# Layer-1 attention reordered, eight gather buffers in the experts of layers 1 and 2, and a layer-3 operand read moved behind the maxima

**Profile.** The page is one execution under the profiler, slowest core; times in us unless marked ns, Lnnn a source line. Parts: engine busy times, 40 slices in busy tenths (PEclk is TensorE's granted clock), DMA queues, the critical chain, the costliest instruction groups (busy, mean ns, idle before and its releaser), DMA issues. The chain is left out here.

```text
span 2867.1 us, 45613 instructions
## 1 busy us (share of the span) xinstructions
PE 2200.6 (77%) x13241; PEld 1646.1 (57%) x13242; DVE 1743.5 (61%) x4336; ACT 1074.8 (37%) x2668; POOL 832.6 (29%) x757
## 2 busy tenths in 40 slices
PE   4988968967376732475999941775999899989999
PEld 3874547847364730364455521664888555547877
DVE  5556965663477348851366668824556677855555
ACT  1653316641044101253444412452333266663332
POOL 2544525437413741375100010773000122200000
PEclk9998969975597556798999975997999899999999
DMA  4110001166605667256222264563000323310000
GB/s 156 38 56 11 1 32 39 36 217 130 177 5 186 134 176 145 58 117 138 61 61 59 60 156 65 111 120 85 1 0 0 85 62 88 93 35 5 7 7 12
DMA packets 283973, 216.96 MB, mean 76 GB/s; under 512 B 103140, under 2 KB 254481, under 8 KB 280753
## 3 DMA queue, kind: packets, MB, share of 16 engines
q1 hardware_dynamic: 249648, 181.06, 23.4%
q0 software_dynamic: 34176, 34.09, 7.3%
HBM read 148.95 MB, written 65.17 MB: 75 GB/s over the span
## 5 line engine op out<-in xcount | busy, mean ns | idle before, releaser
L162 POOL TENSOR_TENSOR fields<-ln_t,power 128x4 f32<-128x4 f32 x96 | 98.3, 1055 | 374.0 <-DVE ln_t L155 373.9
L3368 DVE TENSOR_REDUCE s_mx<-s_sa 128x2 f32<-128x512 f32 x256 | 166.0, 686 | 48.4 <-PE s_sa L3518 47.0
L3448 ACT ACTIVATE s_e<-s_sc 128x512 f32<-128x512 f32 x256 | 149.2, 600 | 93.5 <-PE s_sc L3537 90.7
L3114 PE MATMUL s_z<-s_t,s_mix_h 128*128 128x256 f32 x768 | 171.3, 379 | 0.0
L2019 POOL DMA_INDIRECT acc_dram<-s_yo,s_to_i x96 | 152.4, 1588 | 45.3 <-issue 28.3
L2007 POOL DMA_INDIRECT s_xg<-rows_dram,s_from_i x96 | 94.5, 984 | 222.7 <-DVE s_to_i L2140 194.7
L3114 PEld LDWEIGHTS s_z<-s_t,s_mix_h 128*128 128x128 f32 x768 | 145.8, 190 | 20.6 <-issue 1.0
L2324 PE MATMUL s_hu<-s_xgt,s_w 128*128 128x128 f32 x768 | 117.1, 298 | 7.5 <-issue 6.1
L191 PE MATMUL s_tp<-ident,xn 128*128 128x128 f32 x192 | 39.8, 344 | 107.6 <-DVE xn L181 106.0
L573 DVE SCALAR_TENSOR_TENSOR s_hs<-s_ha,s_b,s_sg 128x128 f32<-128x128 f32 x312 | 87.9, 345 | 52.6 <-ACT s_sg L627 25.2
L3164 PE MATMUL s_z<-xnt,s_wt_w 128*128 128x512 f32 x256 | 118.0, 616 | 1.5 <-ACT xnt L197 1.5
(11 more groups left out here) (548 smaller groups left out, 5923.9 us busy)
## 6 DMA issues: line engine op xcount, KB each, us to landing
s_w<-in_L_ffn_W_dram SPq DMA_DIRECT2D x96, 256.0 KB
s_share<-share_dram SPq DMA_DIRECT2D x32, 512.0 KB, 6.0
acc_dram<-s_zero SPq DMA_DIRECT2D x24, 512.0 KB, 6.1
acc_dram<-fields SPq DMA_DIRECT2D x4, 2048.0 KB, 11.5
fields<-acc_dram SPq DMA_DIRECT2D x16, 512.0 KB, 5.9
table_dram<-s_table_rows SPq DMA_DIRECT2D x2, 3136.0 KB, 10.0
s_wg<-in_L_ffn_w_gate_dram SPq DMA_DIRECT2D x64, 96.0 KB
s_wu<-in_L_ffn_w_up_dram SPq DMA_DIRECT2D x64, 96.0 KB
```

What stands on the lines that cost most here:

```text
L162: pool.tensor_tensor(core.rstd[:, tiles], core.ln_t[:, 2, tiles], core.power[:, 0:CT], ALU.pow).then_inc(s.scale_ready.sem, 1)
L3114: last = pe.matmul(bank(n)[:, o, :], weights[:, f, o * P:(o + 1) * P], src[:, f, :], start=f == 0, stop=f == HALF - 1)
L3368: dve.tensor_reduce(mx[:, i, t, 2 * pairs:2 * pairs + 2], sa[:, n % 2, :, :], AX.X, ALU.max).then_inc(max_done.sem, 1)
L3448: act.activation(e[:, n % RING, :, :], sc[:, n % 2, :, :], ACT.Exp).then_inc(exp_done.sem, 1)
```

**Starting point.**

- median of 3 runs: 2866.97 us (2863.68 to 2868.86)
- the profiled execution: 2868.79 us, span 2867.1 us
- PE busy: 2200.6 us, 77%
- DVE busy: 1743.5 us, 61%
- ACT busy: 1074.8 us, 37%
- POOL busy: 832.6 us, 29%
- layer-1 scatters (L1267), 64 in two stages: 101.7 us busy, 30.0 us idle before them
- layer-1 gathers (L1256), 64: 63.0 us busy, 36.9 us idle before them
- layer-2 scatters (L2019), 96 in two stages: 152.4 us busy, 45.3 us idle before them
- layer-2 gathers (L2007), 96: 94.5 us busy, 222.7 us idle before them

**Computes.**

```python
# layer 1, attention: softmax of q over features, of k over the tokens of a batch
q = softmax(xn @ Wq, axis=-1); k = softmax(xn @ Wk, axis=-2); v = xn @ Wv
ctx = einsum('bnd,bne->bde', k, v) * scale
x = x + (einsum('bnd,bde->bne', q, ctx) / 128) @ Wo + bo

# layer 1, experts (runs twice): 64 experts, 8 a token, at most 64 tokens an expert
h = silu(xb @ w_gate[e]) * (xb @ w_up[e]);  y = h @ w_down[e]   # plus a shared expert
x = x + 0.5 * (sum over a token's experts of weight * y)

# layer 2, experts (runs twice): 48 experts, each takes its 128 best tokens
xg = xn[top_k(logits.T, 128)]
h = gelu(xg @ W1[e] + b1[e]);  y = h @ W2[e] + b2[e]
x = x + 0.5 * (scatter-add of y * softmax weight)

# layer 3, attention: 16 heads of 8 features, ordinary softmax over 256 keys
attn = softmax(q @ k.T / sqrt(8));  x = x + (attn @ v) @ W_o.T
```

**Change tried.** The gather rings of the layer-1 and layer-2 experts get eight buffers (AHEAD) where they had four, with eight semaphores; weights and outputs keep their rings of four. In layer 2 the gathers of experts 32 to 39 are issued in two groups of four, before the scatters of experts 30 and 31, and the second list's exponentials and turning follow expert 31. In layer-1 attention the value projection moves behind the context product, the turning of the chunk after next moves before the output product, VectorE normalises three chunks ahead, and the bias is added in the mixing step and no longer to x in a pass of its own. In layer-3 attention the read of the next chunk's second operands is issued after the placing of this chunk's maxima. The diff, with the renamed indices left out where they only follow from this:

```diff
@@ -102,7 +102,7 @@
         def sb(name, shape, dt=F32):
             return ctx.enter_context(nc.sbuf_tensor(name, shape, dt))
 
-        self.pool_dmas = [Signal(ctx.enter_context(nc.semaphore(f"pool_dma{n}")), 0) for n in range(6)]
+        self.pool_dmas = [Signal(ctx.enter_context(nc.semaphore(f"pool_dma{n}")), 0) for n in range(10)]
         self.fields = sb("fields", [P, TILES, D + 8])
         self.x = self.fields[:, :, 0:D]
         self.sums = self.fields[:, :, D:D + 6]
...
@@ -1251,25 +1252,25 @@
                 pool.wait_ge(shared_stored[q].sem, 16 * (CHUNKS // SHARED))
 
             def gather(n):
-                if n >= RING:
-                    pool.wait_ge(y_kept.sem, y_kept.past(n - RING))
-                pool.indirect_dma_start(xg[:, n % RING, :], None, table,
-                                        bass.IndirectOffsetOnAxis(ap=from_i[:, n:n + 1], axis=0)).then_inc(xg_loaded[n % RING].sem, 16)
-
-            for n in range(RING):
+                if n >= AHEAD:
+                    pool.wait_ge(y_kept.sem, y_kept.past(n - AHEAD))
+                pool.indirect_dma_start(xg[:, n % AHEAD, :], None, table,
+                                        bass.IndirectOffsetOnAxis(ap=from_i[:, n:n + 1], axis=0)).then_inc(xg_loaded[n % AHEAD].sem, 16)
+
+            for n in range(AHEAD):
                 gather(n)
             for n in range(PAIRS):
                 pool.wait_ge(y_kept.sem, y_kept.past(n))
-                if n + RING < PAIRS and n > 0:
-                    gather(n + RING)
+                if n + AHEAD < PAIRS and n > 0:
+                    gather(n + AHEAD)
                 if n > 1:
                     pool.wait_ge(added[n % 2].sem, 16 * (n // 2))
                 pool.indirect_dma_start(sums, bass.IndirectOffsetOnAxis(ap=to_i[:, n:n + 1], axis=0),
                                         yo[:, n % RING, :], None, compute_op=ALU.add).then_inc(added[n % 2].sem, 16)
                 if n == 0:
-                    gather(RING)
-            for q in range(RING):
-                pool.wait_ge(xg_loaded[q].sem, 16 * (PAIRS // RING))
+                    gather(AHEAD)
+            for q in range(AHEAD):
+                pool.wait_ge(xg_loaded[q].sem, 16 * (PAIRS // AHEAD))
             for u in range(2):
                 pool.wait_ge(added[u].sem, 16 * PAIRS // 2)
             s.reset_pool_dmas(pool)
...
@@ -1403,28 +1404,28 @@
 
             def keep(n, q, ring):
                 dve.wait_ge(y_done.sem, y_done.past(n))
-                if q < 2 and ring is not None:
-                    dve.wait_ge(added[q].sem, ring * 32 - 16)
-                elif ring is not None:
-                    dve.wait_ge(added[q % 2].sem, ring * 32)
+                if ring is not None:
+                    dve.wait_ge(added[q % 2].sem, ring * (8 * AHEAD) + 16 * ((q - RING) // 2 + 1))
+                elif q >= RING:
+                    dve.wait_ge(added[q % 2].sem, 16 * ((q - RING) // 2 + 1))
                 e = D + n
                 for b in range(2):
                     lanes = slice(b * CAP, (b + 1) * CAP)
-                    last = dve.tensor_scalar(yo[lanes, q, :], ly[lanes, q % 2, 0:P], xg[lanes, q, bass.ds(e + b * PAIRS, 1)],
+                    last = dve.tensor_scalar(yo[lanes, q % RING, :], ly[lanes, q % 2, 0:P], xg[lanes, q, bass.ds(e + b * PAIRS, 1)],
                                              xg[lanes, q, D + EXPERTS:D + EXPERTS + 1], ALU.mult, ALU.mult)
...
@@ -1663,12 +1664,14 @@
 
         @block.vector
         def _(dve):
-            def maxima(c, u):
+            def maxima(c):
                 dve.wait_ge(projected.sem, projected.past(3 * c))
                 dve.tensor_reduce(kmax[:, :], kp[:, :, :].rearrange("p (b t) n -> p b (t n)", b=BATCHES), AX.X, ALU.max,
                                   negate=True).then_inc(max_ready.sem, 1)
                 dve.wait_ge(projected.sem, projected.past(3 * c + 1))
                 dve.tensor_reduce(qmax[:, :], qp[:, :, :], AX.X, ALU.max, negate=True).then_inc(max_ready.sem, 1)
+
+            def keep_v(c, u):
                 dve.wait_ge(projected.sem, projected.past(3 * c + 2))
                 dve.tensor_copy(vs[:, u, :, :], vp[:, :, :]).then_inc(v_kept.sem, 1)
 
@@ -1682,26 +1685,27 @@
             ln_scales_dve(dve, core, s)
             ln_dve(dve, core, s, 0, 0)
             ln_dve(dve, core, s, 1, 1)
-            maxima(0, 0)
+            maxima(0)
+            keep_v(0, 0)
+            ln_dve(dve, core, s, 2, 0)
             invert(0, 0)
             dve.wait_ge(w_loaded.sem, 80)
 
-            def body(c, u, ahead=2):
+            def body(c, u, ahead=3):
                 if ahead > 0:
-                    maxima(c + 1, 1 - u)
+                    maxima(c + 1)
                 dve.wait_ge(ctx_done.sem, ctx_done.past(c))
                 dve.tensor_copy(ctxt[:, :, :], cm[:, 0, :, :]).then_inc(ctx_kept.sem, 1)
+                if ahead > 0:
+                    keep_v(c + 1, 1 - u)
                 dve.wait_ge(mix_done.sem, mix_done.past(c))
                 for b in range(BATCHES):
-                    last = dve.tensor_scalar(mix[:, b, :], cm[:, 1, b, :], ksum[:, u, b:b + 1], None, ALU.mult)
+                    last = dve.scalar_tensor_tensor(mix[:, b, :], cm[:, 1, b, :], ksum[:, u, b:b + 1], bias[:, :], ALU.mult, ALU.add)
                 last.then_inc(mix_kept.sem, 1)
+                if ahead > 2:
+                    ln_dve(dve, core, s, c + 3, 1 - u)
                 if ahead > 0:
                     invert(c + 1, 1 - u)
-                if ahead > 1:
-                    ln_dve(dve, core, s, c + 2, u)
-                xs = rows(core.x, c * CT, CT)
-                dve.tensor_tensor(xs, xs, bias[:, :].unsqueeze(1).to_broadcast([P, CT, P]), ALU.add)
-                dve.drain()
                 dve.wait_ge(y_done.sem, y_done.past(c))
                 for j in range(CT):
                     xj = core.x[:, bass.ds(c * CT + j, 1), :]
@@ -1710,9 +1714,9 @@
                 dve.drain()
                 new_sums_dve(dve, core, c)
 
-            each_pair(dve, 0, CHUNKS - 2, body)
-            body(CHUNKS - 2, 0, 1)
-            body(CHUNKS - 1, 1, 0)
+            each_pair(dve, 0, CHUNKS - 4, body)
+            for c in range(CHUNKS - 4, CHUNKS):
+                body(c, c % 2, CHUNKS - 1 - c)
 
         @block.scalar
         def _(act):
@@ -1760,6 +1764,8 @@
                     last = pe.matmul(qp[:, j, :], core.xnt[:, u, j * P:(j + 1) * P], wm["Wq"][:, :],
                                      start=True, stop=True)
                 last.then_inc(projected.sem, 1)
+
+            def project_v(c, u):
                 pe.wait_ge(v_kept.sem, v_kept.past(c - 1))
                 pe.wait_ge(x_added.sem, x_added.past(c - 2))
                 for j in range(CT):
@@ -1770,6 +1776,7 @@
             ln_pe(pe, core, s, 0, 0)
             pe.wait_ge(w_loaded.sem, 80)
             project(0, 0)
+            project_v(0, 0)
             ln_pe(pe, core, s, 1, 1)
 
             def body(c, u, ahead=2):
@@ -1791,10 +1798,14 @@
                         j = b * (N // P) + t
                         last = pe.matmul(cm[:, 0, b, :], vs[:, u, j, :], kn[:, j, :], start=t == 0, stop=t == N // P - 1)
                 last.then_inc(ctx_done.sem, 1)
+                if ahead > 0:
+                    project_v(c + 1, 1 - u)
                 pe.wait_ge(ctx_kept.sem, ctx_kept.past(c))
                 for b in range(BATCHES):
                     last = pe.matmul(cm[:, 1, b, :], ctxt[:, b, :], wm["Wo"][:, :], start=True, stop=True)
                 last.then_inc(mix_done.sem, 1)
+                if ahead > 1:
+                    ln_pe(pe, core, s, c + 2, u)
                 pe.wait_ge(mix_kept.sem, mix_kept.past(c))
                 pe.wait_ge(turn_kept.sem, turn_kept.past(2 * c + 1))
                 if ahead > 0:
@@ -1802,8 +1813,6 @@
                 for j in range(CT):
                     last = pe.matmul(vp[:, j, :], qt[:, j, :], mix[:, j // (N // P), :], start=True, stop=True)
                 last.then_inc(y_done.sem, 1)
-                if ahead > 1:
-                    ln_pe(pe, core, s, c + 2, u)
 
             each_pair(pe, 0, CHUNKS - 2, body)
             body(CHUNKS - 2, 0, 1)
...
@@ -2002,24 +2013,27 @@
             def gather(n):
                 if n in (0, LANES):
                     pool.wait_ge(index_ready.sem, index_ready.past(n // LANES))
-                if n >= RING:
-                    pool.wait_ge(xt_done.sem, xt_done.past(n - RING))
-                pool.indirect_dma_start(xg[:, n % RING, :], None, table,
-                                        bass.IndirectOffsetOnAxis(ap=from_i[:, n:n + 1], axis=0)).then_inc(xg_loaded[n % RING].sem, 16)
-
-            for n in range(RING):
+                if n >= AHEAD:
+                    pool.wait_ge(xt_done.sem, xt_done.past(n - AHEAD))
+                pool.indirect_dma_start(xg[:, n % AHEAD, :], None, table,
```

(90 more changed lines are left out.)

**Effect.** Faster: a run takes 1.1% less time than it did.

The changed kernel takes 2833.84 us, the median of 4 runs (2829.87 to 2844.26), against 2867.91 us for the kernel before (4 runs, 2863.68 to 2875.47). The ratio is 0.9888, 95% interval 0.9864 to 0.9913: about 1.1% or 32 us faster, where 23 us were forecast. The profiled execution took 2844.26 us (span 2842.5 us) and is the slowest of the four.

What follows compares the result with a forecast made beforehand. The prediction took GpSimd to bound the layer-1 and layer-2 experts and TensorE's fixed order to bound layer-1 attention. Its sum was 2867 - 11 - 2 - 10 = 2844 us, with layer-3 attention at 0, range 2828 to 2857 us.

Steps and rivals of the forecast that it cites:

- Layer-1 experts: Layer-1 expert stages: GpSimd bounds the pair loop at about 3.2 us; deeper gather buffers fill start waits, 5.5 us a stage, 11 us.
- Layer-1 attention: Layer-1 attention: work put into TensorE's waits cuts the chunk period from 9.0 to 7.5 us, 10 us over 7 periods.
- VectorE's bias pass: Layer-1 attention: VectorE's 0.69 us bias pass disappears, counted within the 10 us gain.
- Layer-2 experts: Layer-2 expert stages: most of the gain at the start is taken back at the second list; 1 us a stage, 2 us.
- this drain: Layer-2 experts: TensorE drains after expert 31 before preparing the second list, so GpSimd idles some 6 us.
- The forecast's 9 us at the start: Layer-2 experts: upper end of the 5 to 9 us forecast as won at the start of a stage.
- Layer-3 attention: Layer-3 attention: the second read starts a few us later but no longer beside the first; 0 within 3 us.
- The late read of the forecast's worst case: Layer-3 attention: read late by 1.5 us in each of 7 chunks, 10.5 us; slower by over 0.2% had chance 0.04.

**Why the prediction was right in direction and range, and where its sum was off.**

**The outcome.** 2844 us was forecast, within 2828 to 2857 us; 2833.84 us was measured. The forecast gain of 23 us was made of 11, 2, 10 and 0 us for four parts; the stages lost 11.6, 7.8, 13.2 and 3.1 us. Every term erred to the same side, so the range was not hit by errors that cancel. The main cause of the gain is layer-1 attention: TensorE's fixed order of work had left it waiting three times in a chunk, and with the new order and the folded bias alone the kernel was 13.8 us faster and the stage went from 81.4 to 67.7 us. Next come the layer-1 experts, 10.6 us with that part alone. The layer-2 part alone gave 13.8 us too, but its own two stages show only 10.0 us of it, and 7.8 us as means of all profiles.

**Layer-1 experts, right.** The step was that GpSimd issues gathers and scatters back to back, 3.2 us a pair, so that a deeper ring of gather buffers (eight for four) can only fill its waits at the start: 5.5 us a stage, 11 us in all. The two stages fell by 6.2 and 5.4 us, 11.6 us together, while one scatter (1.58 us) and one gather (0.98 us) took what they took before. With the gathers after the eighth pair left out each stage fell by another 21 to 22 us, which shows that the gathers on GpSimd were part of the limit; back-to-back issue, with 0.30 us between two, says that it was their issue.

**Layer-1 attention, right mechanism, gain undersized.** The step was a period of 7.5 us in place of 9.0 us, worth 10 us. The period became 6.87 us and the stage lost 13.2 us. The new order (value projection and the turning of the normalised rows moved into TensorE's waits) left only one wait of 0.42 us on TensorE in a chunk. The forecast also counted on VectorE's bias pass of 0.69 us disappearing. That is no gain by itself: with the fold alone the kernel was 0.14% slower (interval 0.01% to 0.27%) and the stage stayed at 81.6 us. On the new order it is worth 2.0 us of the stage, since there VectorE is close to the limit too: with the pass put back the period was 7.30 us, and VectorE's wait of 0.47 us in a chunk had shrunk to one of 0.21 us.

**Layer-2 experts, the term that failed.** The experts' tokens come in two index lists, and the new order empties TensorE before it turns the second. The step was that this drain idles GpSimd for some 6 us and eats most of the 5 to 9 us won at the start: 1 us a stage. Measured were 4.7 and 3.1 us a stage. The drain was sized fairly, 4.74 us of waits in the first stage and 4.71 us in the second, but it was charged in full. The old order had a wait of its own there, 3.06 us for an output and 1.09 us for the indices, 4.15 us in all. The forecast's 9 us at the start seems to hold the first of these, since the grouped row (8.7 us for outputs) doesn't say where they lie. The difference at the boundary is 0.6 us (1.5 us in the second stage, 3.20 to 4.71 us), and the 5.3 us at the start stay as gain, less what the scatters wait for later. A kernel without the drain gained nothing while it asked for the second list too early (287.6 and 286.7 us a stage); with those gathers one expert later its stages took 283.7 and 285.5 us against 286.3 and 286.9 us. So the drain still costs some 1 to 3 us a stage, by one profile.

**Layer-3 attention, small and not settled.** 0 within 3 us was forecast. The step was that the second read, issued a little later, costs and gains nothing. The read moved alone gave 4.6 us (interval 1.1 to 8.3 us), the means of the stage differ by 3.1 us with a scatter of over 10 us, and putting the read back in the whole change cost 0.25% with overlapping intervals. With the read moved alone TensorE's waits for reads fell from 6.0 to 2.8 us. A small gain is likely, but its size is not settled. The late read of the forecast's worst case did not come: moved alone, the kernel was not slower.

**What is open.** The stages' differences add up to 35.7 us and the ratio says 32 us. The four parts run alone add up to 42.8 us. Layer-2 attention, which the change doesn't touch, took 326.4 to 328.2 us in the kernels with all parts and 323.6 to 326.4 us in the others. The cause is open. In layer-1 attention the value projection and the earlier normalising were not told apart, and in layer 2 the deeper ring was not run without the new boundary.

**What to carry to other kernels.**

When an engine issues indirect DMAs back to back, deeper buffers fill only its waits at the start and at breaks in the list; count those waits one by one in the timeline, since a grouped row adds them up and hides where they lie. When a new order brings a wait, subtract the wait that stood at the same place before. A pass taken off an engine that isn't the limit gives nothing; once a new order has removed the other engine's waits, look again, since the same pass may then show.

**What the runs showed of the hardware.**

In layer-3 attention TensorE's clock falls beside rather short waits, and of all stages this one differs most between profiled executions with the same code in it (297.3 to 311.6 us with the old read order, 296.0 to 308.8 us with the new). In the kernel before, TensorE waited 2.75 us for a read of the queries:

```profile
2412.16 0.61 PE L3518 MATMUL s_sa<-s_kx,s_qx 72*128 72x256 bf16 x2 [2.75 <-DMA s_qx<-q_dram]
```

The stretches around it, busy time of PE, PEld, DVE, ACT and POOL with the number of instructions, granted clock, DMA share and GB/s:

```profile
2403.00:2407.00 4.00, 3.65 (x35) 2.38 (x38) 3.55 (x7) 2.67 (x6) 0.00 (x0) 1.00 0.77 150
2407.00:2411.00 4.00, 2.41 (x28) 1.30 (x20) 2.79 (x9) 1.67 (x3) 0.00 (x0) 1.00 0.78 141
2411.00:2415.00 4.00, 2.84 (x18) 1.67 (x18) 1.38 (x2) 1.09 (x2) 0.00 (x0) 0.59 0.78 156
2415.00:2419.00 4.00, 4.00 (x29) 1.93 (x22) 1.38 (x2) 2.23 (x6) 0.00 (x0) 0.50 0.33 59
2419.00:2423.00 4.00, 4.00 (x23) 2.13 (x22) 2.72 (x6) 1.19 (x2) 0.00 (x0) 0.63 0.03 6
```

The granted clock goes from 1.00 (2.4 GHz) to 0.50 (1.2 GHz) towards the end of the wait and is at 0.50 in the stretch after, in which TensorE is fully busy. In the changed kernel the same stands beside a wait of 1.31 us for the maxima:

```profile
2403.00:2407.00 4.00, 2.80 (x29) 1.12 (x27) 2.78 (x7) 2.28 (x4) 0.00 (x0) 1.00 0.27 69
2407.00:2411.00 4.00, 3.68 (x21) 2.03 (x22) 2.52 (x7) 1.19 (x2) 0.00 (x0) 0.53 0.79 199
```

Cut into ten parts, the executions of this stage in which no part between the third and the ninth fell below 0.94 took 296 to 298 us, with the old read order and with the new; those in which one or two parts were at 0.89 or lower took 298 to 312 us. The length of a single wait doesn't decide it. In the kernel before, a wait of 1.65 us for a read at 2518 us left the clock at 1.00; with the bias fold alone the clock fell at 2442.8 us, where the longest wait of the 20 us before was 0.85 us. What does decide it was not found. The Trainium skill, page "TensorE: Matmul & The Clock Gate", section "HAM oscillation — how this bites in real kernels", describes a kernel whose clock is halved again by waits for DMA; the traces here agree in that, with waits for DMA of 2.75 us and 1.31 us beside the falls. The waits that the page draws are longer, about 3 to 5 us.

GpSimd issues indirect DMAs one behind the other, 0.98 us for a gather of 128 rows and 1.58 us for a scatter that adds, with 0.30 us between two, in layers 1 and 2 alike. In layer 0 a scatter of 128 rows that doesn't add took 0.98 us (the mean of 78), with rows of 136 numbers where the adding scatters have 128:

```profile
L425 POOL DMA_INDIRECT y_dram<-s_xg,s_to_ids x78 | 76.8, 984 | 107.3 <-DVE s_xg L584 107.3
```

Whether the adding makes the difference was not tried.

The Trainium skill, page "DMA: Bandwidth & Descriptors", section "Anatomy of one DMA — SWDGE (gpsimd) path", calls the generation of descriptors small and the completion the larger cost. Here both show: the issue is not small, it sets the pace of a pair, 3.2 us, and with the gathers left out waits for landing appear at about 2.4 us a scatter.
